# Building two edge matrices by frames of four tiles in order instead of windows of nodes, with the relation rows made first

## The chip, the cores and the metric

The kernel runs on one core of a Trainium2 chip. The metric is the device time of one execution in microseconds. The profiled execution has a span (from the first to the last instruction of the record) and a time of its own.

## The reference

3125 nodes with 64 features, 103125 edges sorted by destination, each with source, destination, relation type (16) and weight. Four layers, each followed by a layer norm of x + layer(x):

```python
msg = sum over r of (x[src] * (type == r)) @ weight[r];  L0 = segment_sum(msg, dst)
L1 = concat([segment_sum(x[src], dst) / max(deg, 1), x]) @ W.T + b
L2 = segment_sum(x[src] * edge_weight, dst)
spmm(x) = segment_sum(x[src] * edge_weight, dst)
L3 = prelu(feats @ fc_w.T + bias)   # feats: |differences| of spmm^1..4 of x, and spmm^4
```

## The kernel before, in words

All sums over edges are made as dense products. Nodes are numbered as 25 chunks (CH) of 125 (PC). Edges stand in 806 tiles of 128, an edge per partition.

**Preparation.** The edge arrays are converted and turned by TensorE transposes (L1015) so that each tile is a column. From x, transposed by chunks (L999), and the 16 relation matrices, TensorE makes relation rows: 16 x 64 values for each node (L1047, two matmuls of 512 columns per chunk, each issued as two instructions, contraction over 64 rows), ScalarE copies them out of PSUM (L561) and issues the stores to `rel_rows` in DRAM (L563). VectorE works out for every window of nodes which tiles it touches, by way of a table in DRAM.

**Build stage.** Two matrices are made, the weighted adjacency and the edge counts, both [source within its chunk, source chunk, destination]. Destinations go in 25 steps of 125, each of 13 windows of 9 or 10 nodes (325 windows). A window takes four tiles from the first that touches it. For each VectorE makes one-hot selections of the source (L853 for four tiles in f32, L859 cast to bf16) and one-hot keys of (destination, source chunk) of 250 columns (L856), ScalarE the weighted keys (L587), and TensorE multiplies: f32 selection x weighted key (L1103, 2 instructions per matmul), bf16 selection x key (L1105). ScalarE evicts the window (L579) into a stage of two steps, which SyncE stores to DRAM, 2 x 1562 KB per step (L441). Three buffers and a fourth (SLOTS = 4) hold windows. Tiles that a window's four don't cover go through general loops behind `If(some > 0)`; with this input they are seldom needed.

In the same loop layer 0 is summed: GpSimd gathers the relation row of each edge by one indirect DMA per tile (L535, 806 of them, blocks of 30 tiles, two blocks in `gathered`), VectorE makes a one-hot of the destination within its block (L795) and TensorE adds up (L1068). A block's sum is copied (L811), shifted to its chunks by two matmuls (L1073) and added to `acc` (L819). 25 steps take 750 tiles; the last 56 come in two blocks without windows. GpSimd starts once all relation rows are stored (`y_stored`).

**After it.** Norm 0 (L916 and on), then products of node features with column groups of the matrices (L1170, matmuls of 128 rows x 64 columns in column halves of the array, matrix slices streamed from DRAM on SyncE's queue), norms 1 to 3, and the last linear layer (L1209 to L1229).

## Time and profile before

| | |
|---|---|
| median of 3 runs | 1767.64 us (1767.05 to 1795.14) |
| profiled execution | 1767.2 us, span 1765.4 us |
| granted TensorE clock, mean | 0.93 of 2.4 GHz |
| busy: TensorE / its weight loads | 1536.3 / 1136.0 us |
| busy: VectorE / ScalarE / GpSimd | 952.5 / 822.8 / 821.3 us |
| DMA | 307.03 MB, mean 174 GB/s |

In the profile PE is TensorE's matmul side, PEld its weight loads, DVE is VectorE, ACT ScalarE, POOL GpSimd, SP SyncE; a q behind a name is that engine's instruction queue. L12 is line 12 of the kernel. Idle time of an engine is put down to what released it; "issue" means that nothing in the record did. Matmuls overlap in TensorE, so a duration is longer than the distance between two.

### The profile page before, as it was taken

Reading aid. Unit: us, or ns where it says so; the run is one execution under the profiler, and the core shown is the slowest. Engines: PE = TensorE matmul, PEld = TensorE weight load, DVE = VectorE, ACT = ScalarE, POOL = GpSimd, SP = SyncE. Lnnn points to the kernel's source line nnn. Section 1 sums busy time; section 2 is a strip of 40 time slices with the busy share of each in tenths; the row PEclk is TensorE's granted clock in tenths of the full one; section 3 lists DMA queues with packets and bytes.
Section 4 is the critical chain, followed back from the end, with each engine's and each line's share of the span. In section 5 each row is a group of like instructions: output and inputs, shape, how many; then the busy total and the mean of one; then the engine's idle time right before and its main releaser. Section 6 shows DMA issues by size and latency. Waiting matters only on the chain.

```text
span 1765.4 us, 30632 instructions
## 1 busy us (share of the span) xinstructions
PE 1536.3 (87%) x9072; PEld 1136.0 (64%) x9073; DVE 952.5 (54%) x3061; ACT 822.8 (47%) x2086; POOL 821.3 (47%) x833
## 2 busy tenths in 40 slices
PE   4879999999999999999999996469879799999994
PEld 3368888888778788888777785343434445555454
DVE  5388888887788888887888883130010200000024
ACT  3567777777677777777777772010000100000002
POOL 2077777777777777777777777700000000000000
PEclk8989999999999999999999997569989899999996
DMA  3613433233334333333333333149999688887850
GB/s 87 276 26 130 140 98 99 98 99 99 98 116 146 106 98 99 99 99 99 123 134 110 99 98 100 26 189 421 396 420 372 238 313 320 307 326 286 338 210 19
DMA packets 103979, 307.03 MB, mean 174 GB/s; under 512 B 25553, under 2 KB 28857, under 8 KB 103833
## 3 DMA queue, kind: packets, MB, share of 16 engines
q1 hardware_dynamic: 74442, 266.11, 39.3%
q0 software_dynamic: 25792, 26.46, 6.4%
q10 hardware_dynamic: 3600, 13.11, 1.8%
q14 instruction: 126, 1.03, 0.2%
q8 instruction: 19, 0.31, 0.1%
HBM read 211.70 MB, written 93.92 MB: 173 GB/s over the span
## 4 chain that ended last, share of the span: by engine, by line
POOL 42%; PE 28%; issue 13%; DMA 10%; DVE 4%; ACT 1%; SPq 1%; DVEq 0%; PEld 0%; POOLq 0%; ACTq 0%
POOL body L535 42%; PE ps L1170 18%; DMA body<-weights_t 5%; DMA body<-counts_t 4%; PE ps L1103 3%; PE ps L1047 2%; PE ps L1181 2%; PE ps L1229 1%; PE ps L1068 1%; PE ps L1105 1%; DMA body<-rel_rows,body 0%; DVE body L919 0%; DVE body L927 0%; DVE ln_s L916 0%; PE ps L1015 0%
## 5 line engine op out<-in xcount | busy, mean ns | idle before, releaser
L535 POOL DMA_INDIRECT body<-rel_rows,body x806 | 811.1, 1006 | 321.8 <-issue 244.4
L1103 PE MATMUL ps<-body 128*128 128x250 f32 x2600 | 642.0, 391 | 53.8 <-ACT body L587 51.3
L587 ACT ACTIVATE body<-body 128x250 f32<-128x250 bf16 x1300 | 546.3, 494 | 45.7 <-DVE body L856 44.2
L1103 PEld LDWEIGHTS ps<-body 128*128 128x128 f32 x2600 | 481.0, 195 | 109.4 <-ACT body L587 44.3
L1170 PE MATMUL ps<-body 128*64 128x375 f32 (+1 forms) x2700 | 456.8, 469 | 45.3 <-DVE body L927 23.5
L1170 PEld LDWEIGHTS ps<-body 128*64 128x64 f32 x2700 | 214.0, 138 | 284.0 <-issue 178.8
L856 DVE TENSOR_SCALAR body<-body 128x252 bf16<-128x252 bf16 x1300 | 368.7, 363 | 0.0
L579 ACT COPY body<-ps 128x500 f32<-128x500 f32 (+1 forms) x325 | 191.1, 588 | 210.6 <-PE ps L1105 210.1
L1068 PE MATMUL ps<-body 128*128 128x65 f32 x1612 | 229.2, 278 | 68.9 <-DMA body<-rel_rows,body 66.8
L1068 PEld LDWEIGHTS ps<-body 128*128 128x128 f32 x1612 | 213.9, 200 | 82.4 <-issue 69.8
L607 ACT COPY y_t<-ps 128x375 f32<-128x375 f32 (+2 forms) x54 | 24.2, 449 | 481.2 <-PE ps L1170 481.2
L853 DVE TENSOR_TENSOR body<-body 128x512 f32<-128x512 f32 x325 | 222.6, 685 | 8.5 <-PE ps L1105 6.7
L1105 PE MATMUL ps<-body 128*128 128x250 bf16 x1300 | 197.0, 274 | 0.0
L795 DVE TENSOR_SCALAR body<-body 128x128 f32<-128x128 f32 x806 | 184.9, 287 | 1.0 <-DVE body L791 1.0
L969 DVE COPY body<-ps 128x1024 f32<-128x1024 f32 x4 | 4.9, 1225 | 311.8 <-PE ps L1170 311.8
L1105 PEld LDWEIGHTS ps<-body 128*128 128x128 bf16 x1300 | 128.9, 99 | 55.0 <-issue 4.0
L859 DVE CAST body<-body 128x512 bf16<-128x512 f32 x325 | 138.8, 427 | 0.0
L811 DVE COPY body<-ps 128x65 f32<-128x65 f32 x27 | 6.1, 227 | 104.4 <-PE ps L1068 104.4
L573 ACT COPY body<-body 128x12 f32 x325 | 60.9, 187 | 0.0
L617 ACT ACTIVATE body<-body 128x768 f32<-128x768 f32 (+1 forms) x8 | 7.0, 870 | 104.5 <-DVE body L919 104.2
L946 DVE TENSOR_TENSOR x<-ps,rdeg 128x1600 f32<-128x1600 f32 x1 | 1.8, 1825 | 98.7 <-PE ps L1181 98.7
L952 DVE TENSOR_TENSOR x<-ps,body 128x1600 f32<-128x1600 f32 x1 | 1.8, 1825 | 89.7 <-PE ps L1181 89.7
(156 smaller groups left out, 486.4 us busy)
## 6 DMA issues: line engine op xcount, KB each, us to landing
body<-weights_t SPq DMA_DIRECT2D x140, 937.5 KB, 8.2
weights_t<-body SPq DMA_DIRECT2D x24, 1562.5 KB
counts_t<-body SPq DMA_DIRECT2D x24, 1562.5 KB
body<-counts_t SPq DMA_DIRECT2D x40, 937.5 KB, 9.1
body<-rel_rows,body POOLq DMA_INDIRECT x806, 2.4
rel_rows<-body ACTq DMA_DIRECT2D x25, 512.0 KB, 2.6
body<-weights_t_last SPq DMA_DIRECT2D x25, 312.5 KB, 4.8
weights_t_last<-body SPq DMA_DIRECT2D x1, 1562.5 KB
```

Of the source, the lines that this page charges most:

```text
L535: pool.indirect_dma_start(out=gathered[:, b % 2, s, 0:F], out_offset=None, in_=y_dram[:, :], in_offset=bass.IndirectOffsetOnAxis(ap=e_gid[ ...
L573: act.copy(e_stage[:, slot, :].rearrange("p (t k) -> p t k", k=3), e_all[:, bass.ds(lo, TPW), :]).then_inc(staged, 1)
L579: act.copy(stage[:, turn, :, :, START[j]:START[j + 1]].rearrange("p m c d -> p (m c) d"), ps[:, SLOT[j], 0:2 * WC].rearrange("p (m d c) -> ...
L587: last = act.activation(key_w[:, SLOT[j], s, :], key_b[:, SLOT[j], s, 0:WC], ACT.Copy, scale=e_stage[:, j, 3 * s + 2:3 * s + 3])
L795: last = v.tensor_scalar(dsel[:, s, :], iota_f[:, :], dst_stage[:, s:s + 1], None, ALU.is_equal)
L853: v.tensor_tensor(sel_f[:, SLOT[j], :, :], iota_f[:, :].unsqueeze(1).to_broadcast([P, TPW, P]), e_stage[:, j, 0:3 * TPW:3].unsqueeze(2).to ...
L856: last = v.tensor_scalar(key_b[:, SLOT[j], s, :], iota_b[:, 0:WS], base, e_stage[:, j, 3 * s + 1:3 * s + 2], ALU.add, ALU.is_equal)
L859: v.tensor_copy(sel_b[:, SLOT[j], :, :], sel_f[:, SLOT[j], :, :]).then_inc(selb_ready, 1)
L1068: last = pe.matmul(ps[:, 6, 0:D1], dsel[:, s, :], gathered[:, half, s, :], start=(s == 0), stop=(s == n - 1))
L1103: pe.matmul(ps[:, SLOT[j], 0:WC], sel_f[:, SLOT[j], s, :], key_w[:, SLOT[j], s, :], start=(s == 0), stop=(s == TPW - 1))
L1105: last = pe.matmul(ps[:, SLOT[j], WC:2 * WC], sel_b[:, SLOT[j], s, :], key_b[:, SLOT[j], s, 0:WC], start=(s == 0), stop=(s == TPW - 1))
L1170: last = pe.matmul(o, x[:, c, :], m[:, 0:blocks, ci, :], start=(c < 2), stop=(c >= CH - 2))
```

## The change

The windows are replaced by 202 frames. A frame is four tiles in order (two in the last). It covers 20 nodes from the first destination of its first tile; tile s of a frame may only hold nodes of the sub-range SUB[s], of 7 to 11 nodes, so the keys are 175, 225, 250 and 275 columns wide (925 in all, where a window had 1000). TensorE zeroes the two PSUM banks of a frame (`zero`) and adds four tiles into each. Neighbouring frames share their border node: VectorE adds the first node of a frame to the stage (`first_node`), ScalarE evicts the other 19, twice: at the position in a ring of two node blocks (`q`) and at the place that the next turn of the ring needs (`q2`). These positions come from tables, which ScalarE and VectorE read into registers in each frame. Two buffers hold frames. SyncE stores each block of 125 nodes once the frames that reach it are done, as ten transfers.

Gathers, destination one-hots and row sums go by the same frames, seven to a block of 28 tiles (29 blocks). GpSimd waits per frame for the row sums of two blocks before. The selections are four tensor_scalar instead of one tensor_tensor; the keys compare an f32 ramp instead of a bf16 one.

If some tile does not fit its sub-range, a frame reaches more than 20 nodes or a block more than 125, a flag is set (computed by VectorE between the loop and the last block) and everything is built again by a slow way behind `If(flag > 0)`; with this input it is not set.

Ahead of the loop, the relation rows come first: x is transposed in pairs of chunks (13 transposes), the relation matrices are loaded into both partition halves, and a pair of chunks is multiplied in the two row halves of the array (`y_pair`), into three pairs of PSUM banks. ScalarE and, for three chunks, VectorE copy them out; SyncE issues the stores. The edge transposes stand between the pairs; the first and last node of each tile are read off by four matmuls instead of the table in DRAM. Loads are shared between SyncE's and ScalarE's queues.

```diff
+G = 4
+FW = 20
+SUB = [(0, 7), (2, 11), (6, 16), (9, 20)]
+FC = FW * CH
+KW = [(b - a) * CH for a, b in SUB]
+KO = [sum(KW[:s]) for s in range(G)]
+KC = sum(KW)
+NF = -(-TILES // G)
...
+KF = 7
+NT = KF * G
+NB = -(-TILES // NT)
+LOOPS = (NB - 1) // 2
+LAST_F = NF - KF * (NB - 1)
+TPB = NB * NT + NT
...
+RING = 2 * BLK
+SD = FW + RING + FW
...
+YB = 6
+YS = [(0, 1), (2, 3), (6, 7)]
+Y_DVE = (1, 3, 5)
+PAIRS = -(-CH // 2)
...
+def store(i, at, done):
+    for m, to in enumerate((weights_t, counts_t)):
+        for cg in range(CG):
+            sp.dma_start(block_view(to, i)[cg], stage[:, m, CI * cg:CI * cg + CI, at:at + BLK]).then_inc(done, 16)
...
+for i in range(CH):
+    frames = sp.value_load(tab_end[0:1, i:i + 1], min_val=2, max_val=NF + 2)
+    sp.wait_ge(evicted, frames)
     sp.sem_inc(sp_passed, 1)
-    sp.wait_ge(step_done, step + 1)
+    sp.wait_ge(added, frames)
     sp.sem_inc(sp_passed, 1)
-    for m in range(2):
-        sp.dma_start(to[m], stage[:, bass.ds(step % 2, 1), m, :, :].rearrange("p o (a c) d -> p (o a) (c d)", a=CG)).then_inc(blk_stored, 16)
-    sp.wait_ge(blk_stored, 32 * step + 32)
+    store(i, FW + BLK * (i % 2), blk_stored)
+    sp.wait_ge(blk_stored, STORE * i + STORE)
     sp.sem_inc(blk_free, 1)
...
+for b in range(NB):
+    for k in range(frames_of(b)):
+        if b >= 2:
+            pool.wait_ge(rel_done, KF * (b - 2) + k + 3)
+        for s in range(tiles_of(b, k)):
+            t = NT * b + G * k + s
...
+for c in Y_ACT:
+    if c == 12:
+        edges_out(0)
+        edges_out(1)
+    if c == 18:
+        for u in ACT_UNITS[2:]:
+            edges_out(u)
+    y_out(c)
...
+def put_out(f, b, q, q2):
+    act.wait_ge(added, f + 3)
+    act.sem_inc(act_passed, 1)
+    act.wait_ge(evicted, f + 2)
+    act.sem_inc(act_passed, 1)
+    frame = ps[:, 2 * b:2 * b + 2, 0:FC].rearrange("p m (d c) -> p m c d", c=CH)[:, :, :, 1:FW]
+    act.copy(stage[:, :, :, bass.ds(q + 1, FW - 1)], frame)
+    act.copy(stage[:, :, :, bass.ds(q2 + 1, FW - 1)], frame).then_inc(evicted, 1)
...
+        q, q2 = frame_tables(f - 1)
+        act.wait_ge(key_ready, f + 1)
+        for s in range(G):
+            last = act.activation(key_w[:, b, KO[s]:KO[s] + KW[s]], key_b[:, b, KO[s]:KO[s] + KW[s]], ACT.Copy,
+                                  scale=e_stage[:, half, G * k + s, 2:3])
         last.then_inc(keyw_ready, 1)
+        if k == 3 and frames == KF:
+            act.wait_ge(dsel_ready, KF * i + 1)
+            act.sem_inc(act_passed, 1)
+            stage_block(i + 1, 1 - half)
+        put_out(f - 1, 1 - b, q, q2)
...
+def first_node(f, b, q, need):
+    v.wait_ge(blk_free, need)
+    v.wait_ge(win_done, f + 3)
+    v.wait_ge(evicted, f + 2)
+    a = stage[:, :, :, bass.ds(q, 1)].rearrange("p m c o -> p m (c o)")
+    v.tensor_tensor(a, a, ps[:, 2 * b:2 * b + 2, 0:CH], ALU.add).then_inc(added, 1)
...
+        q = range_of(v, tab_q, f, FW + RING - 1)
+        need = range_of(v, tab_need, f, CH + 2, 1)
+        if k == 3:
+            c0 = range_of(v, tab_c0, i, CH - 1)
         if k == 0:
+            v.wait_ge(staged, i + 1)
+        v.wait_ge(win_done, f + 1)
+        for s in range(G):
+            last = v.tensor_scalar(sel_f[:, b, s, :], iota_f[:, 0:P], e_stage[:, half, G * k + s, 0:1], None, ALU.is_equal)
+        last.then_inc(self_ready, 1)
+        for s in range(G):
+            last = v.tensor_scalar(key_b[:, b, KO[s]:KO[s] + KW[s]], iota_f[:, CH * SUB[s][0]:CH * SUB[s][1]],
+                                   e_stage[:, half, G * k + s, 1:2], None, ALU.is_equal)
+        last.then_inc(key_ready, 1)
+        v.wait_ge(self_ready, f + 1)
+        v.tensor_copy(sel_b[:, b, :, :], sel_f[:, b, :, :]).then_inc(sel_ready, 1)
+        first_node(f - 1, 1 - b, q, need)
+        v.wait_ge(rel_done, f + 1)
+        for s in range(G):
+            last = v.tensor_scalar(dsel[:, b, s, :], iota_f[:, 0:P], e_stage[:, half, G * k + s, 3:4], None, ALU.is_equal)
+        last.then_inc(dsel_ready, 1)
+        if k == 1:
+            block_out(i - 1, 1 - half, i)
+        if k == 3:
+            block_add(i - 1, c0)
...
+for m, bound in enumerate((dmin, dmax)):
+    for s in range(G):
+        n = len(range(s, TILES, G))
+        v.tensor_tensor(t_v[:, 0:n], bound[0:1, s:TILES:G], dmin[0:1, 0:G * n:G], ALU.subtract).then_inc(spread_step, 1)
+        v.wait_ge(spread_step, 2 * (G * m + s) + 1)
+        v.tensor_reduce(t_w[:, m, s:s + 1], t_v[:, 0:n], axis=AX.X, op=ALU.min if m == 0 else ALU.max).then_inc(spread_step, 1)
+        v.wait_ge(spread_step, 2 * (G * m + s) + 2)
...
+for s, (a, b) in enumerate(SUB):
+    link(v.tensor_scalar(t_x[:, 1:2], t_w[:, 0, s:s + 1], float(a), None, ALU.is_lt))
+    link(v.tensor_tensor(t_x[:, 0:1], t_x[:, 0:1], t_x[:, 1:2], ALU.add))
...
+link(v.tensor_scalar(count_f[:, :], dmin[:, 0:TILES], blk_end[:, :], None, ALU.is_lt))
+link(v.tensor_reduce(counts[:, 1:2], count_f[:, :], axis=AX.X, op=ALU.add))
+link(v.tensor_scalar(count_f[:, :], dmax[:, 0:TILES], float(PC), blk_end[:, :], ALU.add, ALU.is_lt))
+v.tensor_reduce(counts[:, 2:3], count_f[:, :], axis=AX.X, op=ALU.add).then_inc(xcols_ready, 1)
...
+step(NB - 1, 0, LAST_F)
+q = range_of(v, tab_q, NF, FW + RING - 1)
+need = range_of(v, tab_need, NF, CH + 2, 1)
+first_node(NF - 1, (NF - 1) % 2, q, need)
+v.wait_ge(xcols_put, 1)
...
+def y_pair(q):
+    pe.wait_ge(xt_copied, q // 4 + 1)
+    chunks = [c for c in (2 * q, 2 * q + 1) if c < CH]
+    for c in chunks:
+        if c >= 3:
+            wait_y_copied(pe, c - 3)
+    for hh in range(2):
+        for k, c in enumerate(chunks):
+            last = pe.matmul(ps[:, YS[c % 3][hh], :], xt[F * k:F * k + F, q, :], rel_sb[F * k:F * k + F, 8 * hh:8 * hh + 8, :].rearrange(FLAT),
+                             start=True, stop=True)
+            if hh == 1:
+                last.then_inc(y_put, 1)
...
+for q in range(6):
+    y_pair(q)
+edges((0, 1))
+for q in range(6, 9):
+    y_pair(q)
+edges(range(2, 10))
+for q in range(9, 11):
...
+def zero(bank, width):
+    return pe.matmul(ps[:, bank, 0:width], zero_row[0:1, 0:P], zero_row[0:1, 0:width], start=True, stop=False, skip_group_check=True)
...
+def frame_sums(f, b, tiles):
+    pe.wait_ge(evicted, f + 1)
+    pe.wait_ge(added, f + 1)
+    zero(2 * b, FC)
+    zero(2 * b + 1, FC)
+    pe.wait_ge(sel_ready, f + 1)
+    pe.wait_ge(keyw_ready, f + 1)
+    for m, (sel, key) in enumerate(((sel_f, key_w), (sel_b, key_b))):
+        for s in range(tiles):
+            last = pe.matmul(ps[:, 2 * b + m, CH * SUB[s][0]:CH * SUB[s][1]], sel[:, b, s, :], key[:, b, KO[s]:KO[s] + KW[s]],
+                             start=False, stop=(s == tiles - 1), skip_group_check=True)
+    last.then_inc(win_done, 1)
+def frame_rows(i, half, k, f, b, landed_, tiles, last_one):
+    pe.wait_ge(dsel_ready, f + 2)
+    pe.wait_ge(rows_landed[half][k], landed_)
+    if k == 0:
+        pe.wait_ge(rel_out, i + 1)
+    for s in range(tiles):
+        last = pe.matmul(ps[:, 6 + half, 0:D1], dsel[:, b, s, :], gathered[:, half, G * k + s, :],
+                         start=(k == 0 and s == 0), stop=(last_one and s == tiles - 1))
+    last.then_inc(rel_done, 1)
```

## Rows read from the trace of the kernel before

**Rows 1.** The page's slices: busy tenths of GpSimd in 40 slices of the span.

```profile
POOL 2077777777777777777777777700000000000000
```

**Rows 2.** The page's chain that ended last, by engine.

```profile
POOL 42%; PE 28%; issue 13%; DMA 10%; DVE 4%; ACT 1%; SPq 1%; DVEq 0%; PEld 0%; POOLq 0%; ACTq 0%
```

**Rows 3.** View of line 535: durations min/median/max, starts; its idle; who waited.

```profile
L535 POOL DMA_INDIRECT body<-rel_rows,body x806: 940/946/1657, 87.6 to 1143.1; - x162
...
  PE ps L1068: 66.8, 47
```

**Rows 4.** Stretches of the span, busy us of each engine, clock, DMA share, GB/s.

```profile
37.00:84.00 47.00, 45.24 (x113) 19.77 (x111) 21.20 (x55) 25.40 (x26) 0.00 (x0) 1.00 0.66 265
97.00:137.00 40.00, 37.35 (x220) 32.52 (x221) 34.03 (x117) 30.20 (x82) 30.86 (x31) 0.94 0.14 37
...
1098.00:1143.00 45.00, 20.14 (x78) 17.75 (x78) 5.98 (x28) 0.00 (x0) 34.03 (x36) 0.50 0.12 27
```

**Rows 5.** Timeline (start, us, engine, line) where norm 0 begins.

```profile
1150.24 1.76 DVE L916 TENSOR_REDUCE ln_s<-body 128x25 f32<-128x1600 f32 x1
```

**Rows 6.** Timeline of the preparation, up to the first gather.

```profile
11.23 5.50 PE L999 MATMUL ps<-ident,x 128*64 128x128 f32 x25 [11.23 <-POOL body L523]
...
37.43 14.00 PE L1047 MATMUL ps<-rel_sb,body 64*128 64x512 f32 x32
...
39.45 1.01 ACT L561 COPY body<-ps 128x1024 f32<-128x1024 f32 x1 [2.36 <-PE ps L1047]
...
87.63 1.13 POOL L535 DMA_INDIRECT body<-rel_rows,body  x1 [76.45 <-DMA rel_rows<-body]
```

**Rows 7.** Timeline in a product: weight loads of column halves, two at a time.

```profile
1180.60 0.14 PEld L1170 LDWEIGHTS ps<-body 128*64 128x64 f32 x2 [0.18 <-issue]
1180.92 0.14 PEld L1170 LDWEIGHTS ps<-body 128*64 128x64 f32 x2 [0.18 <-issue]
```

**Rows 8.** Timeline of VectorE over one window.

```profile
415.53 0.68 DVE L853 TENSOR_TENSOR body<-body 128x512 f32<-128x512 f32 x1
416.13 1.10 DVE L856 TENSOR_SCALAR body<-body 128x252 bf16<-128x252 bf16 x4
417.15 0.42 DVE L859 CAST body<-body 128x512 bf16<-128x512 f32 x1
417.49 0.67 DVE L795 TENSOR_SCALAR body<-body 128x128 f32<-128x128 f32 x3
418.07 0.68 DVE L853 TENSOR_TENSOR body<-body 128x512 f32<-128x512 f32 x1
```

**Rows 9.** Timeline of GpSimd over the same stretch.

```profile
415.61 1.42 POOL L535 DMA_INDIRECT body<-rel_rows,body  x1 [0.30 <-issue]
417.33 1.05 POOL L535 DMA_INDIRECT body<-rel_rows,body  x1 [0.30 <-issue]
```

**Rows 10.** Timeline beside a dense run of L795, behind the windows.

```profile
1088.70 4.42 DVE L795 TENSOR_SCALAR body<-body 128x128 f32<-128x128 f32 x22
1090.49 1.07 POOL L535 DMA_INDIRECT body<-rel_rows,body  x1 [0.30 <-issue]
```

**Rows 11.** Timeline of TensorE in one window.

```profile
1066.08 1.91 PE L1103 MATMUL ps<-body 128*128 128x250 f32 x8
...
1067.83 0.59 PE L1105 MATMUL ps<-body 128*128 128x250 bf16 x4
...
1068.26 0.78 PE L1068 MATMUL ps<-body 128*128 128x65 f32 x6
```

**Rows 12.** Timeline of VectorE: a copy behind a register load.

```profile
93.16 0.17 DVE L758 COPY body<-body 128x12 f32 x1 [0.59 <-issue]
```

**Rows 13.** Groups by line and form: busy us, mean ns | idle before.

```profile
L587 ACT ACTIVATE body<-body 128x250 f32<-128x250 bf16 x1300 | 546.3, 494 | 45.7 <-DVE body L856 44.2
...
L579 ACT COPY body<-ps 128x500 f32<-128x500 f32 x200 | 120.9, 605 | 167.3 <-PE ps L1105 167.3
```

**Rows 14.** The page's DMA queues: packets, MB, share of 16 engines' span.

```profile
q0 software_dynamic: 25792, 26.46, 6.4%
```

1124 lines of the change are left out of this document (533 added, 591 removed).

## The prediction

> **What bounds the kernel now.** I read the busy shares by slices first, then the chain that ended last, then the view of the line that heads it, then the timeline of the seams. The slices show GpSimd at a flat 7 tenths from slice 2 to 25 [rows 1]. The chain gives 42% of the span to GpSimd at L535, the gathers of relation rows; TensorE has 28% [rows 2]. L535 issues 806 gathers with starts from 87.6 to 1143.1 us: 1055.5 / 805 = 1.311 us each, with no wait between them but a fixed gap of 0.30 us, and TensorE waits 66.8 us for what they bring [rows 3]. TensorE is 93% busy at 0.94 of its clock while the windows run [rows 4], so it looks like the bound; but GpSimd goes from gather to gather with the same gap, and TensorE is the one that waits. The gather stream sets the pace (a step of 30 tiles lasts 30 x 1.311 = 39 us), with TensorE, VectorE and ScalarE close behind. So this stage ends at (start of the first gather) + 805 paces + tail. After it come 615 us of column-group products which the change doesn't touch. The sum is therefore: norm 0 begins at 1150.24 (L916) [rows 5]; what comes after is 1765.4 - 1150.2 = 615.2 us, and 1.8 us lie outside the span (execution 1767.2, median of runs 1767.6).
>
> **Part 1: rows first, in pairs of row halves.** L1047 starts at 37.43 and the first gather at 87.63 [rows 6]. The conversions and transposes of the edge arrays stood before it; now only the loads and transposes of x do. These began at 11.23 with 25 transposes [rows 6]; 13 wider ones, with the relation weights (now loaded twice, on ScalarE's queue) sharing the DMA engines with x, I put at 13 us for the first row matmul. L1047 issues 32 instructions in 14.00 us [rows 6] at the 2.4 GHz level (1.00, [rows 4]), less the drain 0.43 each; four per chunk make 1.72 us. Do two row halves run side by side? No row shows row halves. The nearest are the column halves of L1170, where the loads of two 375-column instructions come every 0.31 us, that is 0.16 each against 0.31 if one followed the other (0.43 x 375/512) [rows 7]: a full factor of 2. I take that value; the other end is no overlap. So a pair of chunks needs 1.72 us of TensorE instead of 3.44. But PSUM has a ring of three chunks, and pair q+1 waits for the copy of the first chunk of pair q: 1.72 + 1.01 (L561 [rows 6]) + about 0.4 for matmul drain and two hand-overs = 3.15 us per pair, 39 us in all, 6 less than the present 45. At the 1.2 GHz level the same cycle is 4.9 us, 61 us in all; TensorE would be 55% busy in the fast cycle, and the only stretch near that (45% busy, 1098 to 1143) sat at 0.50 [rows 4], so I can't exclude it. What is now woven between the pairs: 7 edge transposes (hidden in a copy wait), 28 more (0.25 us each, less a hidden 1.4: +6), the four matmuls of the first and last nodes (+3). Last row put: 13 + 39 + 9 = 61 at the high clock, 83 at the low; last copy and store +4. SyncE now issues the stores (0.33 us each); 25 x 512 KB in about 40 us is close to what the DMA engines moved before (265 GB/s at 0.66 busy, [rows 4]: 400 at most, 33 us), so they don't set it. First gather: 66 or 87; I take 75, 12.6 earlier.
>
> **Part 2: the pace of the gathers.** Same 806 gathers. In the quiet stretch 36 of them take 45 us, 1.25 each [rows 4]; so 1.311 holds 0.06 of interference, 50 us over the stage. Its cause shows where the two engines' timelines are laid side by side [rows 8, 9]: the gather that starts at 415.61, inside the L853 of 415.53, lasts 1.42 instead of 0.94; the one that starts at 417.33, inside the cast L859 of 417.15, lasts 1.05. By start, 167 of all 806 fall inside an L853 and lose 28 us; casts cost 19, the tensor_scalar operations 3. The change replaces L853 (a tensor_tensor with two inputs in SBUF) by four tensor_scalar of 128 columns: -28. Casts go from 325 to 202: -7. Against that, tensor_scalar grow from 2106 to 2424 and all have f32 input; in the dense run of 22 L795 one gather lasts 1.07 [rows 10] and its neighbours 0.94 to 1.00, about 0.04 over 0.94 on average, and such operations will start or run in half of all starts: +13 with the 3 they cost now. Sum: 50 - 28 - 7 + 10 = 25 us, a pace of 1.28, 1030 us. Bounds: 1.25 and 1.31.
> The Trainium skill (SBUF — State Buffer, section "Who interferes with whom") says that a VectorE instruction with two SBUF inputs contends with a GpSimd instruction that reads SBUF, and that copy, cast and tensor_scalar in a two-port mode contend too, the second to issue fully blocking. By that rule the swap of L853 gives little back.
>
> **Part 3: do frames keep up?** A frame is four tiles, so its gathers take 4 x 1.28 = 5.1 us; 202 frames replace 325 windows, 808 tile products 1300. The load of each engine per frame, from its present instructions:
> TensorE: 925 f32 columns, L1103 taking 1.91 for 1000, 1.75; bf16 0.59 x 0.925 = 0.55; two zeroing matmuls of 500 bf16 columns, no row shows them, at most 0.43 x 500/512 each and more likely half: 0.4; eight L1068 at 0.13 = 1.0. Sum 3.7 [rows 11].
> VectorE: in steady state L853, four L856, L859 and three L795 take 2.54 us [rows 8]: from start to start 0.60, 1.02, 0.34, and 0.20 per L795. New: eight at 0.20 = 1.6; four keys of 925 elements in all, f32 to bf16: 1.0 if read as fast as the cast L859 reads, 1.5 if at half that; cast 0.33; first-node addition 0.25; block work 0.2 on average. Sum 3.4 to 3.9, plus bubbles: two register loads per frame (0.59 of issue time ahead of the copy at L758 [rows 12]) that mostly run under the queued dsel operations; +0.3 and +0.3 for waits: 4.0 to 4.5.
> ScalarE: L587 takes 546.3 / 1300 = 0.42 each, 1.68 for 1000 columns, 1.6 now; two evictions of 950 elements where L579 takes 0.605 for 500 [rows 13]: 1.0 each. Sum 3.6 to 3.9.
> The new wait is a ring: first-node addition of frame f waits for its sums and for eviction f-1; eviction f waits for that addition; behind it on ScalarE stand the weighted keys of f+2, behind the addition on VectorE dsel and the selections. Two buffers; following it round I get 3.8 us at least. So all stand under 5.1, by 12 to 25%, and the gathers remain the bound: cutting matrix work by 40% is worth nothing in itself here. It hides under the gathers; were that cover gone it would cost (frame - 5.1) x 202. Per-block stores become ten transfers in pieces of 500 bytes, 6400 in all; the nearest small packets are those of the gathers' queue, 1 KB in the mean, 6.4% x 16 x 1765 / 25792 = 0.07 us each [rows 14]: 28 us at most per block of 41, and the ring of two blocks leaves about 35. Hidden, by little if the bound holds.
>
> **Part 4: the seam at the end.** Before, 7.1 us lie between the last gather's start and norm 0 [rows 3, 5]. Now VectorE does the flag's checks between the loop and the last block: 16 reductions and subtractions over 202 elements (about 0.4 each), some 25 small ones at 0.2, four over 806: 16 us. It has 8 us of lead; then six frames at 4.0 take 24 us while GpSimd's last 22 gathers take 28. So it ends about 4 us after the last landing; then 12 small operations (2.8), block_out, turn, addition (2.2), flag load, branch and exit (2.5): norm 0 about 16 us after the last gather's start: 9 more than now.
>
> **Sum.** 75 + 805 x 1.28 = 1105; + 16 = 1121; 29 less than 1150. 1121 + 615.2 + 1.8 = **1738 us**. Range of this case 1715 to 1765.
>
> **The rivals.** (That the change falls into its slow way is none: in the sorted destinations of this input every tile lies within its sub-range, the frames advance by 18 nodes at most, the blocks by 112.)
> A: rows at the high clock throughout and a pace near 1.255: 66 + 1010 + 15 = 1091, total 1708. For it: the seam inside L1047 is dense and the L853 pattern is gone; against: TensorE's idle in each pair.
> B: the lock passes to the tensor_scalar operations, which start more often: the pace stays 1.31. 75 + 1055 + 16 = 1146, total 1763: no change. For it: the 1.05 and 1.07 in [rows 9, 10]; against: they are 0.2 us long, and a gather loses only what is left of one. It is what the page of the Trainium skill named in Part 2 would have.
> C, on the other side: the ring of waits across VectorE, ScalarE and TensorE becomes the bound. It decides from 5.12 us per frame; each 0.1 us above is 20 us. Candidates: register loads in front of every frame not hidden, keys at half rate, TensorE falling to 1.2 GHz in its idle (3.7 becomes 6.5). At 5.5: 74 + 1111 + 27 (flag checks now in full, tail) = 1212, total 1829. Over 2% slower from 5.4. For it: two buffers where there were three and a fourth; against: the sums of Part 3.
> D: row halves don't overlap: first gather at about 85, total 1748; inside the forecast's range.
>
> **Chances.** Forecast case 0.50 (with D), A 0.20, B 0.13, C 0.17. A measurement here tells about 2%: 1732 and 1803. A, and a third of the forecast case, lie below 1732: 0.36. C lies above 1803 in most of its outcomes: 0.13. Within: 0.51. The range goes from 1700, which takes in most of A's spread about 1708, to 1805, which leaves out most of C.
>
> **What the new profile would show.** Part 1: first gather near 75; row matmuls of both halves starting in pairs; clock 1.00 or 0.50 between 13 and 61. Part 2: mean start-to-start 1.28 and few durations over 1.1. Part 3: TensorE waiting on gathers most of each frame, GpSimd never waiting for rel_done; frames every 5.1 us; TensorE's share of the stage near 70%. Part 4: 16 us between the last gather and norm 0. It is wrong if frames follow each other at more than 5.1 with gathers landed ahead, or if the products change their 615 us.

## The result, and the profile after

The changed kernel takes 1773.3 us (median of 10 runs, 1770.1 to 1780.2); its ratio to the kernel before is 1.0039, 95% interval [1.0021, 1.0057]. The forecast was 1738: a gain of 29 us, where a loss of 7 was measured. About half of the kernel before's executions take 1787 to 1814 us and the others 1760 to 1774; every ratio here is to these others, while "less" and "more" in us are differences of medians to the changed kernel's 1773.3.

The profiled execution has a span of 1775.4 us. Set against the sum of the prediction:

```
                                        forecast   changed    before
first gather starts                       75         80.6       87.6
to the last gather (805 paces)          1030       1031.5     1055.5
last gather to last addition into acc     14         22.6        }
that addition to norm 0                    2         25.0        } 7.1
norm 0 to the end                        615.2      615.7      615.2
```

The sum of the last two gaps is the seam: 47.6 us where 16 were forecast. That alone is 31.6 of the 39 us by which the span misses; the first gather gives 5.6 more. Now the rows, in the order of time. First, the slices of the changed kernel (GpSimd, granted clock and DMA share in tenths):

```profile
POOL 1177777777777777777777777000000000000000
PEclk9888888988889888898887987769989899999996
DMA  5516668867676666686587776549999688787840
```

GpSimd's line is what it was [rows 1]; the clock wavers between 8 and 9 tenths through the loop, and the DMA engines stand at 6 to 8 tenths.

The start, from the timeline of the changed kernel (start, duration, engine and line):

```profile
2.95 19.23 SPq L377 DMA_DIRECT2D body<-src  x1
...
24.35 3.09 PE L1065 MATMUL ps<-ident,x 128*128 128x128 f32 x13 [24.35 <-DMA x<-x]
...
27.37 3.42 PE L1076 MATMUL ps<-rel_sb,body 64*128 64x512 f32 x8
...
35.13 1.99 PE L1076 MATMUL ps<-rel_sb,body 64*128 64x512 f32 x8 [1.16 <-ACT body L597]
...
38.27 1.99 PE L1076 MATMUL ps<-rel_sb,body 64*128 64x512 f32 x8 [1.16 <-ACT body L597]
```

and its windows (busy time of TensorE, its weight loads, VectorE, ScalarE and GpSimd, then granted clock, DMA share, GB/s):

```profile
12.00:24.00 12.00, 0.00 (x0) 0.00 (x0) 0.00 (x0) 1.28 (x1) 0.00 (x0) 1.00 0.15 39
30.00:60.00 30.00, 20.54 (x96) 9.15 (x92) 13.66 (x17) 15.97 (x18) 0.00 (x0) 1.00 0.77 311
```

x lands at 24.3 us, where the transposes of the kernel before began at 11.23 [rows 6]. For 12 us nothing computes, and the DMA engines move 39 GB/s where they move 311 later, while SyncE sits 19 us in the issue of the next load. From there on the rows go as forecast: a pair every 3.14 us (35.13, 38.27) at a clock of 1.00, eight row-half products in 1.99.

The gathers, in the view of their line (duration min/median/max, first and last start; idle time by its cause):

```profile
L547 POOL DMA_INDIRECT body<-rel_rows,body x806: 940/944/2012, 80.6 to 1112.1; - x162
...
  issue: 240.8, 790
...
  PE ps L1174: 4.6, 15
```

The pace is 1031.5 / 805 = 1.281 [rows 3: 1.311], and GpSimd waits 4.6 us in all for a buffer. The end, from the timeline:

```profile
1087.38 0.49 DVE L867 TENSOR_TENSOR body<-body 1x201 f32<-1x201 f32 x1
...
1103.80 0.87 DVE L843 TENSOR_SCALAR body<-body 128x128 f32<-128x128 f32 x4 [0.37 <-issue]
...
1107.47 4.19 PE L1164 MATMUL ps<-body 128*128 128x175 f32 x12 [16.08 <-ACT body L640]
...
1111.81 0.25 DVE L815 TENSOR_TENSOR body<-body,ps 128x50 f32 x1 [2.65 <-PE ps L1164]
...
1112.08 0.99 POOL L547 DMA_INDIRECT body<-rel_rows,body  x1 [0.30 <-issue]
...
1115.71 0.25 DVE L815 TENSOR_TENSOR body<-body,ps 128x50 f32 x1
...
1117.11 2.21 PE L1164 MATMUL ps<-body 128*128 128x175 f32 x12 [0.17 <-ACT body L640]
...
1130.64 0.25 DVE L815 TENSOR_TENSOR body<-body,ps 128x50 f32 x1 [2.31 <-ACT body L628]
...
1133.47 4.21 SPq L442 DMA_DIRECT2D weights_t_last<-body  x5
1134.68 0.29 DVE L829 TENSOR_TENSOR body<-body,ps 125x130 f32 x1 [1.33 <-PE ps L1147]
1137.72 10.53 SPq L442 DMA_DIRECT2D counts_t_last<-body  x5
1159.23 0.18 DVE L986 TENSOR_SCALAR deg<-body 128x25 f32<-128x25 f32 x1 [24.26 <-SPq L457]
...
1159.68 1.76 DVE L971 TENSOR_REDUCE ln_s<-body 128x25 f32<-128x1600 f32 x1
...
1179.31 10.22 SPq L475 DMA_DIRECT2D body<-counts_t  x7
```

The last block's frames begin only after the checks (L867 onward, 16.4 us), at 1103.80. When the checks begin, the last block's first gather has already landed, at 1085.8 by the packet records: VectorE has no lead over the gathers here. The first frame behind them multiplies for 4.19 us (L1164) where a later one takes 2.21; TensorE had waited 16 us, and its granted clock from 1107 to 1112 is 0.50. From then on a full frame takes 3.5 to 4.2 us (L815 at 1111.81, 1115.71 and so on). The last first-node addition is at 1130.6, the last addition into acc (L829) at 1134.68: here everything that norm 0 reads is done. Then VectorE stands 24.26 us, released by SyncE (L457). SyncE had issued the last block's stores from 1133.5, waited until they landed, and only then read the flag; VectorE passes when all three readers have counted. From norm 0 on nothing has changed (615.7 us against 615.2). The last row is the first load of the products.

### The profile page after: what moved, and what is told of

It reads as the page before. It is cut to its first block, busy times and chain, and to the rows that moved or that the text cites. A ratio compares the mean times of both kernels' runs of the same rounds, so it can differ in the third digit from the quotient of the medians.

```text
span 1775.4 us, 29039 instructions
## 1 busy us (share of the span) xinstructions
PE 1418.9 (80%) x8002; PEld 964.0 (54%) x8003; DVE 805.1 (45%) x3137; ACT 767.7 (43%) x1369; POOL 793.0 (45%) x830
## 4 chain that ended last, share of the span: by engine, by line
PE 29%; POOL 26%; DMA 19%; issue 11%; DVE 8%; ACT 2%; DVEq 2%; SPq 2%; ACTq 1%; PEld 0%; POOLq 0%
POOL body L547 26%; PE ps L1241 17%; DMA body<-weights_t 6%; DMA body<-rel_rows,body 5%; PE ps L1164 5%; DMA body<-counts_t 4%; PE ps L1252 2%; DVEq L395 2%; DVE body L843 2%; PE ps L1174 1%; PE ps L1076 1%; DVE body L846 1%; SPq L442 1%; DMA x<-x 1%; PE ps L1300 1%
## 5 line engine op out<-in xcount | busy, mean ns | idle before, releaser
L547 POOL DMA_INDIRECT body<-rel_rows,body x806 | 787.2, 977 | 300.1 <-issue 240.8
L1164 PE MATMUL ps<-body 128*128 128x175 f32 (+5 forms) x2418 | 527.3, 375 | 140.6 <-ACT body L640 140.0
L1164 PEld LDWEIGHTS ps<-body 128*128 128x128 f32 (+1 forms) x2418 | 399.1, 181 | 302.1 <-issue 246.6
L640 ACT ACTIVATE body<-body 128x175 f32<-128x175 bf16 (+3 forms) x808 | 327.7, 477 | 277.8 <-DVE body L846 277.5
L843 DVE TENSOR_SCALAR body<-body 128x128 f32<-128x128 f32 x808 | 184.7, 307 | 203.8 <-issue 174.8
L1174 PEld LDWEIGHTS ps<-body 128*128 128x128 f32 x1612 | 216.0, 207 | 76.7 <-issue 58.3
L627 ACT COPY body<-ps 128x950 f32 x203 | 195.3, 962 | 86.4 <-DVE body L815 82.9
L846 DVE TENSOR_SCALAR body<-body 128x175 bf16<-128x175 f32 (+3 forms) x808 | 232.2, 349 | 0.0
L660 ACT COPY y_t<-ps 128x375 f32<-128x375 f32 (+2 forms) x54 | 24.2, 449 | 478.4 <-PE ps L1241 478.4
L628 ACT COPY body<-ps 128x950 f32 x203 | 197.3, 972 | 0.0
L854 DVE TENSOR_SCALAR body<-body 128x128 f32<-128x128 f32 x808 | 181.3, 302 | 0.0
L1137 PE MATMUL ps<-body 1*128 1x500 bf16 x407 | 126.5, 392 | 0.6 <-DVE small L799 0.6
L815 DVE TENSOR_TENSOR body<-body,ps 128x50 f32 x203 | 49.2, 243 | 137.4 <-PE ps L1164 134.6
L850 DVE CAST body<-body 128x512 bf16<-128x512 f32 x202 | 85.7, 424 | 0.0
```

What stands on the lines that cost most here:

```text
L547: pool.indirect_dma_start(out=gathered[:, b % 2, G * k + s, 0:F], out_offset=None, in_=y_dram[:, :], in_offset=bass.IndirectOffsetOnAxis(a ...
L627: act.copy(stage[:, :, :, bass.ds(q + 1, FW - 1)], frame)
L628: act.copy(stage[:, :, :, bass.ds(q2 + 1, FW - 1)], frame).then_inc(evicted, 1)
L640: last = act.activation(key_w[:, b, KO[s]:KO[s] + KW[s]], key_b[:, b, KO[s]:KO[s] + KW[s]], ACT.Copy, scale=e_stage[:, half, G * k + s, 2:3])
L843: last = v.tensor_scalar(sel_f[:, b, s, :], iota_f[:, 0:P], e_stage[:, half, G * k + s, 0:1], None, ALU.is_equal)
L846: last = v.tensor_scalar(key_b[:, b, KO[s]:KO[s] + KW[s]], iota_f[:, CH * SUB[s][0]:CH * SUB[s][1]], e_stage[:, half, G * k + s, 1:2], Non ...
```

## The experiments

All start from the changed kernel, some of them on top of edits shown before, except one that starts from the kernel before. "Norm 0" is the start of the reduction with which it begins, in the profiled execution.

**SyncE reads the flag ahead of the last stores.**

```diff
             for i in range(CH):
+                if i == CH - 1:
+                    sp.wait_ge(flag_ready, 1)
+                    flag = sp.value_load(tab_flag[0:1, 0:1], min_val=0, max_val=TILES)
+                    sp.sem_inc(flag_read, 1)
```

> The changed kernel with one thing moved: SyncE waits for the flag, reads it and counts flag_read before it issues the last block's stores, instead of after they have landed. Theory 1 (the end of the building is held by SyncE's flag read behind the last stores): the 24.3 us in which VectorE stands idle before the degree operation go, norm 0 moves from 1159.7 to about 1135.5, and the time falls by 24 us, to about 1750. Rival (the stores gate the products anyway, because the slices' first loads cannot start before they have landed near 1158): loads of the products now begin 19.6 us after norm 0, so near 1155; at most 3 us are given back: a fall of 21 us. Rival (another release is nearly as late): a fall under 5 us.

1760.8 us, ratio 0.9936 [0.9886, 0.9987]: 13 us less than the changed kernel, not 24. Its timeline:

```profile
1092.96 0.50 DVE L868 TENSOR_TENSOR body<-body 1x201 f32<-1x201 f32 x1
...
1139.39 4.21 SPq L442 DMA_DIRECT2D weights_t_last<-body  x5
1139.72 0.29 DVE L830 TENSOR_TENSOR body<-body,ps 125x130 f32 x1 [0.88 <-PE ps L1148]
...
1141.77 1.76 DVE L972 TENSOR_REDUCE ln_s<-body 128x25 f32<-128x1600 f32 x1
...
1170.17 2.80 SPq L476 DMA_DIRECT2D body<-counts_t  x5
```

The wait is gone: norm 0 comes 2.1 us after the addition. But the second theory (the stores gate the products) had a point and undersized it: the products' first load is issued 28.4 us after norm 0 instead of 19.6, because it still waits for the stores, which now take 31 us from first issue to landing (1139.4 to 1170.2). So of the 24 us in front of norm 0, 9 come back behind it. This profile also shows what the medians hide: its last addition comes 37.4 us after the last gather's start (1102.33), where the changed kernel's came after 22.6. The checks begin at 1092.96, and the last block's first gather had landed 12 us before, at 1080.8. The edit touches nothing in that stretch, so how far the frames trail the gathers when the loop ends differs from one execution to the next; the ten executions spread from 1749.0 to 1773.6 us.

**x in three pieces**, 96, 16 and 13 partitions instead of 96 and 29.

```diff
-            sp.dma_start(x0[96:PC, :, :], x_view[96:PC, :, :]).then_inc(x_loaded, 16)
+            for a, b in ((96, 112), (112, PC)):
+                sp.dma_start(x0[a:b, :, :], x_view[a:b, :, :]).then_inc(x_loaded, 16)
```

> The changed kernel with x loaded in three pieces, partitions 0 to 95, 96 to 111 and 112 to 124, instead of two, 0 to 95 and 96 to 124. Theory 1 (the piece of 29 partitions goes through a single DMA engine, 725 pieces of 256 bytes one after the other): x is there near 11 us instead of 24.3, the loads of the edges behind it are issued at once, the first gather starts near 68 instead of 80.6, and the time falls by 12 to 13 us, to about 1761. Rival (x is late because the relation weights are loaded twice and the edges share the DMA engines with it): x moves by under 3 us and the time does not change measurably.

1767.0 us, ratio 1.0004 [0.9978, 1.003], 6 us less than the changed kernel where 12 to 13 were expected; the profiled execution is 11 us shorter (span 1764.2), and the two intervals touch, so the profile shows this gain better than the time. x is there at 12.0, 12.3 us sooner: it was the piece of 29. The timeline shows why the first gather gains only 9.1 (71.45):

```profile
12.59 2.06 ACTq L380 DMA_DIRECT2D body<-weight  x1
...
14.68 1.28 ACT L589 ACT_TABLE_LOAD   x1 [14.53 <-issue]
...
15.98 1.08 ACT L589 COPY body<-ps 128x512 f32<-128x512 f32 x2
...
71.45 1.13 POOL L548 DMA_INDIRECT body<-rel_rows,body  x1 [57.95 <-DMA rel_rows<-body]
```

ScalarE issues loads until 14.65, then loads its table, and its first copy starts at 15.98, 4 us after x. The Trainium skill ("DMA: Bandwidth & Descriptors", section "Why a DMA increments its semaphore by 16 and not by 1") says that a DMA runs on the largest number of engines up to 16 that divides its slowest dimension on both sides. By that rule 96 or 16 partitions take sixteen engines, 13 take thirteen, and 29 take one. The trace agrees for the 29: 725 pieces of 256 bytes from 2.6 to 24.2 us are 0.030 us each, one after the other, and the 96 partitions took no part in that wait.

**The flag checks ahead of the loop.** The block of VectorE code from last_node to xcols_ready is moved in front of the loop, unchanged.

> The changed kernel with VectorE's flag checks (16 us) moved from between the loop and the last block to ahead of the loop. Theory 1 (at the end they are in the open, at the start they hide under the gathers' lead): frames start 16 us later and catch up with the gathers; the last addition into acc comes near 10 us after the last gather's start instead of 22.6, norm 0 and the time fall by about 12 us, to about 1761. Rival (frames have no slack, the lost 16 us stay): gathers wait for rel_done, their stream ends up to 16 us later, and the time stays or grows. Rival (the last block's stores set the end whatever VectorE does): the fall is under 4 us.

1769.1 us, ratio 1.0006 [0.9972, 1.004]. In the profile the last addition comes 16.0 us after the last gather's start (22.6 before the edit) and norm 0 at 1149.5, 10.2 earlier. That this is near the 12 expected is in part luck: 6.6 us are the edit's, 5.6 a gather stream that ended sooner (pace 1.275), and 2.0 went back in the wait for the store. The last addition was expected 10 us after the last gather; it came at 16 because the last gathers landed late, as the runs with large pieces show further down. The time fell by 4 us only. In the profiles of kernels with the same loop the pace alone ranges from 1.270 to 1.281, 9 us over the stream, so a single such gain is barely resolved.

**The three edits together.**

> The changed kernel with the three edits together: x in three pieces, flag checks ahead of the loop, SyncE's flag read ahead of the last stores. If the terms add: 12.5 for x, 12 for the checks, 24 for the flag read, less about 4 because the products' first loads then wait for the last stores: the time falls by about 44 us, to about 1728, 2.5% under the kernel before. If frames are the bound rather than the gathers, the first two give nothing and about 1750 is left.

1744.5 us, ratio 0.988 [0.9845, 0.9916]: 29 us under the changed kernel. A fall of 44 us was expected. Norm 0 is at 1114.05, 45.6 earlier: 9.5 from x, 6.5 from the checks, 22.7 from the flag read, and 7.0 from a gather stream at a pace of 1.273, which no edit made. But the first load of the products is at 1141.37, again 27.3 us after norm 0: the last block's stores now hold 8 us of the gain, twice what I had allowed.

**Stores in pieces of 2500 bytes**, from a fixed tile: what is stored is not the matrices.

```diff
-    sp.dma_start(block_view(to, i)[cg], stage[:, m, CI * cg:CI * cg + CI, at:at + BLK]).then_inc(done, 16)
+    sp.dma_start(whole_view(to, i)[cg], y_rows[:, 0, 0:SL]).then_inc(done, 16)
```

> The changed kernel, whose stores of a finished block write the same bytes in pieces of 2500 bytes instead of 500, from a fixed tile; what is stored is not the matrices. Theory 1 (the 6400 pieces of 500 bytes cost about 0.065 us each on 16 engines, so a block's store takes 26 us whatever its bytes): with 1280 pieces the last store is done in about 8 to 14 us after it is issued, norm 0 comes 12 to 16 us earlier (near 1146) and the DMA share over the loop falls from 0.68 to under 0.35; the pace of the gathers stays 1.28; the time falls by 12 to 17 us. Rival (the stores are bound by their bytes or by the issue on SyncE, 4.2 and 10.5 us): norm 0 moves by under 4 us.

1751.6 us, ratio 0.9924 [0.9896, 0.9952], 22 us less than the changed kernel. Timeline of its end, then the window of its loop and of the changed kernel's (the share of the DMA engines is the last number but one):

```profile
1104.18 0.95 POOL L553 DMA_INDIRECT body<-rel_rows,body  x1 [0.30 <-issue]
...
1119.62 2.64 SPq L448 DMA_DIRECT2D weights_t_last<-body  x5
1120.83 0.29 DVE L835 TENSOR_TENSOR body<-body,ps 125x130 f32 x1 [1.33 <-PE ps L1153]
...
1131.39 0.18 DVE L992 TENSOR_SCALAR deg<-body 128x25 f32<-128x25 f32 x1 [10.27 <-SPq L463]
```

```profile
100.00:1080.00 980.00, 828.64 (x4356) 632.70 (x4356) 665.97 (x2820) 657.78 (x1186) 745.30 (x771) 0.88 0.35 105
```

```profile
100.00:1080.00 980.00, 797.36 (x4312) 618.97 (x4311) 651.38 (x2777) 648.35 (x1174) 746.56 (x767) 0.88 0.68 101
```

A fall of 12 to 17 us was expected, from the store alone. From the first store's issue to VectorE's release it takes 11.8 us instead of 25.8, for the same bytes. The DMA share falls from 0.68 to 0.35 (the other profiles with small pieces and the same loop have 0.74 to 0.79). There is a second effect, which the packet records show (32 packets of each gather; last end minus the gather's start): rows land 3.4 us after the start in the median of the changed kernel and over 8.1 in one gather of ten; here 2.2 and 3.6; in the kernel before 2.1 and 5.1. The checks begin at 1073.03, 7.0 us before the last block's first gather has landed (1080.0), and the last addition comes 16.7 us after the last gather although the checks still stand in between. So the small pieces cost at the end twice: frames that start with a backlog, and a store that nobody hides.

**The selections made by one tensor_tensor again**, as before the change.

```diff
-                    for s in range(G):
-                        last = v.tensor_scalar(sel_f[:, b, s, :], iota_f[:, 0:P], e_stage[:, half, G * k + s, 0:1], None, ALU.is_equal)
-                    last.then_inc(self_ready, 1)
+                    v.tensor_tensor(sel_f[:, b, :, :], iota_f[:, 0:P].unsqueeze(1).to_broadcast([P, G, P]),
+                                    e_stage[:, half, G * k:G * k + G, 0:1].to_broadcast([P, G, P]), ALU.is_equal).then_inc(self_ready, 1)
```

> The changed kernel with the four comparisons of 128 columns that make the selections put back into one tensor_tensor over 512 columns with two inputs in SBUF, as the kernel before had it. Theory 1 (the tensor_tensor is what lengthens gathers that start beside it): gathers that start inside it take 1.1 to 1.5 us, the mean gather grows by 0.02 to 0.035 us, the pace goes from 1.281 to about 1.30 to 1.315, and the time grows by 16 to 28 us. Rival (the interference is the same whatever the form of the operation): the pace stays at 1.281 and the time moves by under 3 us.

1787.9 us, ratio 1.0124 [1.0094, 1.0153], 15 us more; pace 1.291. Both lie just short of what was expected (16 to 28 us, 1.30 to 1.315), well away from the rival.

**The reverse, in the kernel before:** its tensor_tensor replaced by four tensor_scalar.

```diff
-                    v.tensor_tensor(sel_f[:, SLOT[j], :, :], iota_f[:, :].unsqueeze(1).to_broadcast([P, TPW, P]), ...
+                    for s in range(TPW):
+                        last = v.tensor_scalar(sel_f[:, SLOT[j], s, :], iota_f[:, 0:P], e_stage[:, j, 3 * s:3 * s + 1], None, ALU.is_equal)
+                    last.then_inc(self_ready, 1)
```

> The kernel before with its one tensor_tensor that makes a window's four selections replaced by four tensor_scalar of 128 columns; nothing else. Theory 1 (it was the tensor_tensor that lengthened the gathers): the mean gather falls from 1.0 to about 0.97, the pace from 1.311 to about 1.28, and the time by 16 to 28 us. Theory 2 (as the run with the tensor_tensor put back suggests, it costs about 0.015 us per gather and not 0.035): the pace falls to 1.29 to 1.30, and the time by 8 to 15 us. Rival (TensorE, 93% busy, takes over as the bound, or the four operations interfere as much): under 3 us.

1799.4 us, ratio 1.0128 [1.0032, 1.0224], with one of its four runs at 1775.9. The time is not the answer here, since the relation rows of its profiled execution ran in part at the lower clock (two more executions lie as high). Its windows over them and the view of its gathers:

```profile
37.00:84.00 47.00, 45.95 (x79) 18.76 (x79) 21.06 (x53) 17.23 (x17) 0.00 (x0) 0.69 0.45 181
84.00:110.00 26.00, 25.80 (x32) 9.71 (x30) 0.09 (x1) 7.86 (x8) 0.00 (x0) 0.50 0.39 158
```

```profile
L535 POOL DMA_INDIRECT body<-rel_rows,body x806: 940/968/1260, 113.9 to 1175.2; - x162
...
  issue: 242.9, 797
  DMA rel_rows<-body: 102.7, 1
```

The second window stands at 0.50 where the kernel before showed 1.00 up to 84 [rows 4], and the first gather is 26 us late (113.9 against 87.6). From the first gather on it can be compared: 1797.0 - 113.9 = 1683.1 against 1765.4 - 87.6 = 1677.8 us, pace (1175.2 - 113.9) / 805 = 1.318 against 1.311. No gain at all: the rival, not the two theories, as far as one profile tells. Laid side by side, gathers by the VectorE instruction running when they start, the later one where two overlap (count, summed excess over 0.94 us, worked out from the starts and durations of both engines' instructions):

```
                        before        before, four    changed       changed, one
                                      tensor_scalar                 tensor_tensor
tensor_tensor select    96, 28.3      -               -             97, 16.4
tensor_scalar select    -             191,  8.0       125,  4.2     -
keys (bf16 out)        222,  2.8      218, 17.0       142, 17.0     112, 11.9
cast                   246, 19.7      175, 27.7        95,  1.8     133,  1.7
dsel tensor_scalar      66,  1.9       77,  5.6       144,  3.7     161,  5.0
none                   150,  0.7      127,  0.8       259,  1.2     271,  0.9
all others                 0.1            0.2            1.6          1.3
```

In the kernel before, the 28 us of the tensor_tensor do not vanish with it; they turn up under keys, cast and selections. The Trainium skill (SBUF — State Buffer, section "Who interferes with whom") says that copy, cast and tensor_scalar in a two-port mode contend with GpSimd as well. The table agrees in that gathers lengthen beside all of them; which of these operations ran in such a mode no row shows. In the changed kernel the form is worth 8 us of excess between these two profiles, and 9 to 17 us against the other profiles with the four tensor_scalar (their gathers' durations sum to 778.0 to 785.7 us, here 787.2, with the tensor_tensor 794.8). Between the kernel before and the changed one the excess differs by 24 us; what is not the form's goes with a VectorE that has fewer casts and more free time: 259 gathers start beside nothing instead of 150. What fewer casts and more free time count for apart was not measured.

**Half of the matrix products**, tiles 0 and 1 of each frame only, so the matrices are incomplete.

```diff
-                    for s in range(tiles):
+                    for s in range(2):
```

> The changed kernel with only two of the four tiles of every frame multiplied into the matrices (two f32 and two bf16 products left out per frame, so the matrices are incomplete); gathers, selections, keys, evictions and stores stay. Theory 1 (the gathers set the pace, frames only follow): the pace stays at 1.281 +-0.005 and only the tail of the last frames shrinks, under 8 us in all. Rival (frames bind at least in part, through the ring of waits): the gathers' stream ends more than 10 us earlier and the time falls by more than 15 us.

1784.8 us, ratio 1.0103 [1.0072, 1.0134]: slower by 12 us, with half of the stage's largest work gone. The window of its loop:

```profile
100.00:1080.00 980.00, 894.43 (x3163) 659.31 (x3163) 659.66 (x2782) 646.03 (x1174) 745.62 (x770) 0.50 0.78 102
```

TensorE issues 3163 matmuls instead of 4312 and is busy longer, 894 us instead of 797, since the granted clock is 0.50, the 1.2 GHz level, all through, against 0.88. So the run did not try what it was meant to, a TensorE with less to do. It still speaks for theory 1: with TensorE busy 12% longer the pace is 1.276, inside the 1.270 to 1.281 of the same loop. But the last block's frames, which nothing hides, run at the low level too: last addition 30.4 us after the last gather, 22.6 in the changed kernel.

**The f32 products twice**, so the weights are doubled.

```diff
-                for m, (sel, key) in enumerate(((sel_f, key_w), (sel_b, key_b))):
+                for m, (sel, key) in ((0, (sel_f, key_w)), (0, (sel_f, key_w)), (1, (sel_b, key_b))):
```

> The changed kernel with the four f32 products of every frame issued twice (the weights come out doubled): about 2 us more of TensorE per frame of 5.12 us. Theory 1 (a frame needs 4.0 to 4.4 us and is hidden up to 5.12): a frame becomes 5.9 to 6.5 us, the gathers wait for rel_done from some block on, and the time grows by 150 to 280 us. Rival (a frame is bound by VectorE and ScalarE, and TensorE has 2 us to spare): the time grows by under 40 us.

1911.1 us, ratio 1.0819 [1.0776, 1.0862], from two executions: 138 more, just under the range. The view of its gathers:

```profile
L547 POOL DMA_INDIRECT body<-rel_rows,body x806: 938/944/2009, 81.1 to 1176.8; - x162
...
  issue: 211.8, 695
  PE ps L1174: 107.2, 110
```

Now GpSimd waits 107 us for TensorE, and the last addition comes at 1265.9. From 85 us on, less the checks' 16, that is 5.8 us per frame, above 5.12, and the rival (TensorE 2 us to spare) falls. Most frames follow each other at 5.1 us there; stops of VectorE at turns of the loop and the work per block make the rest. Without the doubling the last block of the changed kernel shows a frame directly, where nothing but frames is left to do: 3.5 to 4.2 us, 0.9 us or more below 5.12.

**The last block in two contiguous tiles** on top of the three edits: ScalarE copies the weights, GpSimd the counts, and ten stores in pieces of 2500 bytes follow. The counts go through y_t, which is free until the products; x1t moves behind the tiles.

```diff
+            act.copy(flat_w.rearrange("p (c s) -> p c s", s=BLK), stage[:, 0, :, at:at + BLK]).then_inc(flat_made, 1)
+            pool.tensor_copy(flat_c.rearrange("p (c s) -> p c s", s=BLK), stage[:, 1, :, at:at + BLK]).then_inc(flat_made, 1)
...
+                        sp.dma_start(whole_view(to, i)[cg], src[:, SL * cg:SL * cg + SL]).then_inc(done, 16)
```

> The version with the three edits (x in three pieces, checks ahead of the loop, flag read ahead of the last stores), and besides the last block is first copied into two contiguous tiles, the weights by ScalarE and the counts by GpSimd, about 3 us each side by side, and stored in pieces of 2500 bytes. In the version with three edits the products' first load was issued at 1141.4, about 8 us after own_put allowed it, because the last stores in 500-byte pieces take about 30 us. Theory 1 (only those pieces hold it): the stores are done about 16 us after the last addition, before own_put, the first load is issued at own_put, near 1133, and the time falls by 8 us more, from 1744.5 to about 1736. Rival (the products' loads wait for something else, or the copies delay norm 0): no change, or 3 us more.

1735.4 us (1734.4 to 1739.7), ratio 0.9833 [0.9815, 0.985]. Its end:

```profile
1113.93 2.82 ACT L681 COPY body<-body 128x3125 f32<-128x3125 f32 x1
...
1114.18 2.80 POOL L578 COPY y_t<-body 128x3125 f32<-128x3125 f32 x1 [11.87 <-ACT body L652]
1115.28 0.29 DVE L856 TENSOR_TENSOR body<-body,ps 125x130 f32 x1 [1.33 <-PE ps L1174]
...
1117.01 2.79 SPq L453 DMA_DIRECT2D weights_t_last<-body  x5
...
1117.32 1.76 DVE L998 TENSOR_REDUCE ln_s<-body 128x25 f32<-128x1600 f32 x1
...
1137.12 2.76 SPq L495 DMA_DIRECT2D body<-counts_t  x5
```

The copies take 2.8 us beside each other and beside the last addition; norm 0 is 2.0 us after that, and the first load 19.8 us after norm 0, where own_put allows it.

**All stores in large pieces, on top of the three edits** (what is stored is not the matrices): the ceiling.

> The version with the three edits, with all blocks stored from a fixed tile in pieces of 2500 bytes (what is stored is not the matrices): the ceiling of what larger pieces can give. Theory 1 (small pieces cost in two places: behind the last block, and by gathered rows that land up to 10 us late beside a store): gathers land 2 to 4 us after their start, the last addition comes 12 to 16 us after the last gather's start, the first load at own_put; time 1730 to 1736. Rival (the late landings also slow the gather stream): the pace falls below 1.265 and the time below 1728.

1726.9 us, ratio 0.9787 [0.9768, 0.9807]. The expected range ended at 1730. Last addition 7.7 us after the last gather, where 12 to 16 were expected; first load at 1128.8; pace 1.276, so late landings don't slow the stream.

**The edge weights' loads issued by SyncE**, on top of the four edits.

```diff
-            load_edges(act, weight_in, w_f, w_edge_loaded, 4)
+            load_edges(sp, weight_in, w_f, w_edge_loaded, 4)
```

> The version with the four edits, and besides the loads of the edge weights are issued by SyncE behind those of the types, instead of by ScalarE. In the versions with x in three pieces x was there at 11.8 us, but ScalarE issued those loads until 14.5 and then loaded its table, so its first copy began at 15.84, and the first gather came 9 us earlier than in the changed kernel instead of 12.5. Theory 1 (ScalarE's issue time holds the first copies): its first copy begins near 12.7, the first gather near 68, and the time falls by 3 us, from 1735.4 to about 1732. Rival (SyncE, or the copies of the edge weights that come late, hold the rows instead): no change, or up to 3 us more.

1730.9 us, ratio 0.9804 [0.9772, 0.9836]. ScalarE's first copy is at 13.04 and the first gather at 66.83, 4.5 us earlier. This is the fastest kernel whose outputs are those of the reference: 2.0% under the one before, 42 us under the changed one.

## Why the prediction was wrong

**Part 4, the seam, is the step that failed**, in two terms. It followed VectorE's list to the end ("flag load, branch and exit (2.5): norm 0 about 16 us after the last gather's start") and left out the one wait in it that another engine answers. SyncE is one of the three readers of the flag and had the last block's stores ahead of that read; VectorE stood 24.26 us for it, of the 39 us that the span is off. With the read moved ahead of the stores norm 0 follows the addition by 2.1 us instead of 25.0. The second term is "It has 8 us of lead". The checks were sized right (16 us), but they began 1.6 us after the last block's first gather had landed (1087.38 against 1085.8) and not 8 before, and the first frame behind them ran its products at the 0.50 clock; the last addition is 8.6 us later than forecast. With the stores in large pieces the lead was there (7.0 us), so it is the late landing of rows beside the stores that took it.

**Part 3, the stores.** The bound of 0.07 us per piece was close: 25.8 and 31 us for 6400 pieces on 16 engines are 0.065 and 0.077 each. "Hidden, by little" held for the 24 blocks before the last as far as free blocks go: their stores take 24 to 26 us (26 to 31 in the other profiles with small pieces), and in no profile does a first-node addition stand idle over 2.9 us for one. The last block has no next block to hide under, and the step did not ask about it; nor what a queue with a DMA share near 1 does to the gathers' landing. A frame's first-node addition comes 11.0 us after its last gather's start in the median of the changed kernel and 3.6 with large pieces: most of that trail is made by the stores.

**Part 3, the frames: right in size.** A frame alone takes about 3.9 us; with the 0.7 that the doubled run has on average over its usual frame (5.8 against 5.1) that makes an estimated 4.6 in the mean, where VectorE's 4.0 to 4.5 were the largest sum. Not foreseen: at six turns of the loop VectorE stands idle for 7.9 to 9.4 us before a turn's first frame, and nothing in the record releases it (L843 at 238.2, 450.2, 520.1, 736.6, 807.7 and 1020.5; in the loop of the kernel before such stops of VectorE stay at 5.4 us or less). The slack of the frames hid these stops too. That the clock answers a lighter TensorE with its lower level stood there only as a danger of case C. It came in the run with half of the products, which took 12 us more.

**Part 1.** Row halves overlap, the pair takes 3.14 us (3.15 forecast), the clock stays high. The start of it was the weak term: 13 us for the first row product, taken from how the kernel before began, although the change cuts x at 96 instead of 112 partitions. 27.4 was measured, and x was there at 12.0 once its last 29 partitions were loaded as 16 and 13. The rest went by the high-clock working: its 66 for the first gather and the 14.4 of x make 80.4, and 80.6 came. Only because I had taken 75, between the two clocks, does the first gather miss by no more than 5.6; that is luck.

**Part 2, the pace.** 1.281 for 1.28, with the reason half right. It took 28 us off for L853 and put 10 back for tensor_scalar, 18 on balance; the tensor_tensor put back lengthens the changed kernel's gathers by 8 to 17 us. Rival B's mechanism was real in the kernel before, where the interference does pass to the other operations; that the changed kernel escapes it by the work that its VectorE no longer does fits the table but was not tried alone.

**The rivals.** None of them is what happened; B and D lay nearest in time. Norm 0 to the end was unchanged, as stated.

## What to carry to other kernels

Where a stage ends with a join of all engines, write down for each what it still has queued ahead of its arrival; an asynchronous store with a wait behind it counts in full. Work that is hidden in the steady state is open in the last round: cost that round by itself. Here a DMA's time lay in its number of pieces and in how its outer dimension divides, so check both whenever a change moves a cut.

## What the runs showed of the hardware

- A piece of 29 partitions took from 2.6 to 24.2 us for 181 KB, beside 600 KB in 96 partitions, nearly all of whose packets had run before 6 us.
- 3.2 MB in 500-byte pieces took 24 to 31 us to store, in 2500-byte pieces 11 to 12. Beside the small pieces one gather in ten lands over 8.1 us after its start, beside the large ones over 3.6.
- TensorE with half of the products was granted 0.50 in the whole loop while 91% busy at that level; with the full work 0.88 at 81%; with the f32 work doubled 0.95 at 92%. With half of the work gone the engine was busy longer, 894 us for 797.
- The row products of the kernel before ran at 1.00 to the end in its profiled execution; the same products ran at 0.50 in the last 26 us in that of its version with four tensor_scalar. In all twelve profiled executions with rows made in pairs of row halves the clock stood at 1.00 from 28 to 62 us. What decides it stays open.
